# Summing the two partition halves of the edge logs on TensorE instead of on ScalarE, GpSimd and VectorE

## The chip, the cores and the metric

The kernel runs on one core of one Trainium2 chip. The metric is device time in microseconds of one execution, given as the median of three. The core has five engines that work in parallel, each through its own queue in order: TensorE (PE in the profile; PEld is its load of weights), VectorE (DVE), ScalarE (ACT), GpSimd (POOL), and SyncE (SP), which here starts the transfers. Semaphores tie them together. [...]

## What is computed

Two layers on 64 graphs of 128 nodes with 64 features. The first weighs neighbours by a small network on each entry of the adjacency matrix; the second is a Chebyshev graph convolution with four terms. Each ends in a residual and a layer norm. Cut to what matters:

```python
def L0(x, distances, W1, b1, W2, b2):            # distances = adj, 64 x 128 x 128
    centers = 0.1 * jnp.arange(150)
    e_k = jnp.exp(-10.0 * (distances[..., None] - centers) ** 2)
    h = ssp(e_k @ W1 + b1)                       # ssp(v) = softplus(v) - log 2
    w_l = ssp(h @ W2 + b2)                       # one vector of 64 per edge
    return jnp.sum(x[:, :, None, :] * w_l, axis=2)

def L1(x, graph, weight, bias):                  # L: graph Laplacian of adj
    T0, T1 = I, L;  T2 = 2 L T1 - T0;  T3 = 2 L T2 - T1
    return sum(T_k @ x @ weight[k] for k in range(4)) + bias

x = layernorm(x + L0(x, adj, ...))
x = layernorm(x + L1(x, adj, ...))
```

## The kernel before

Layer 0 needs, for every node, the sum of softplus over its edges, that is, the log of a product of (1 + exp). Most entries of `adj` are zero, so the first three quarters of the kernel sort the entries of each row, keep the largest ones (`CAPS`), and send them in 72 units of 1024 edges through TensorE, ScalarE and VectorE. VectorE gathers the products in `PR`; ScalarE takes their logs (`logs`, L370) into `LNP`, which is a view of `V`: 64 graphs, and for each a matrix of 128 partitions by 128 nodes. A partition holds one feature for one half of the neighbours, so partitions p and 64 + p must still be added. A flag says whether the kept entries sufficed; it is read back on every engine, and a general path is skipped.

Then comes the tail, which the change is in. The graphs go through it in 8 groups of 8 (`GROUPS`, `GR`). Per group g, in the order of the data:

- `fold(g)` on TensorE turns each graph's logs so that nodes lie on partitions. Before, it is eight transposes through `QF`, a view of the PSUM tile `Z0` whose 128 columns per graph hold both halves side by side. The halves are then added with the constant `C1` (the share of the empty edges): ScalarE copies the first half into `half` (`copy_half`, L418; both `half` and `v2` are views of `stage`), GpSimd adds `C1` (`half_sums`, L1097, into `v2`), VectorE adds the second half (in `start1`, L961, into `v`). For group 0 VectorE does GpSimd's part as well (L956).
- `start1(g)` on VectorE goes on: times `X` (L963), row sum (L921), subtract the mean into `xc1` (L922). ScalarE squares (`squares1`, L430), VectorE sums the squares (L972), ScalarE takes the inverse root (`root1`, L435 and L438), VectorE scales to `x1s` (L982). GpSimd prepares the residual `xb` (L1107 and L1113).
- `transpose_x1(g)` (L661) on TensorE; ScalarE copies the result (`copy_x1t`, L412).
- `make_b3`, `make_b2`, `make_b1`, `make_result` on TensorE: the four terms (`term`). `make_b3` is four matmuls with the weights `wl`; each of the others is four steps of one such matmul and two with the Laplacian `LT`. ScalarE copies `Q3` (L424) and `Q2` (L450), VectorE makes `b1s` (L977).
- `start2` (L944, L921, L922), `squares2` (L457), `variance2` (L928), `root2` and `finish` (L933): the second layer norm. SyncE writes the result out.

Every engine has its order written out by hand, as a pipeline over groups. One trip of TensorE's loop is `transpose_x1(g)`, `fold(g + 2)`, `make_b1(g - 1)`, `make_b3(g)`, `make_result(g - 1)`, `make_b2(g)`. On ScalarE it is `copy_x1t(g)`, `root2(g - 2)`, `copy_half(g + 2)`, `copy_b3(g)`, `squares1(g + 2)`, `copy_b2(g)`, `root1(g + 2)`, `squares2(g - 1)`. On VectorE it is L972, `variance2`, L977, L982, `start1(g + 2)`, `finish`, `start2(g - 1)`. Ahead of the loop TensorE does `fold(0)`, ten matmuls on zeros, `fold(1)`, fifteen more, and the first group's transposes.

Of the kernel before, what the change touches and what calls it, by code (L numbers as in the profile page):

```python
# [6 lines left out]
B, N, F = 64, 128, 64  # L7
# [15 lines left out]
GROUPS = B // 8  # L23
# [44 lines left out]
GR = 8  # L68
# [18 lines left out]
def build(nc, x, adj, W1, b1, W2, b2, WL, biasL, c_e, c_f, out):  # L87
# [5 lines left out]
    with ctx:  # L93
        def sb(name, shape, dt=f32):
            return ctx.enter_context(nc.sbuf_tensor(name, shape, dt))
# [24 lines left out]
        ce = sb("ce", [128, KCH * UB * 128], mybir.dt.uint16)  # L120
        cf = sb("cf", [128, 1 + 128 + 128])
        identb = sb("identb", [128, 128], bf16)
# [30 lines left out]
        def small(buf, k, n=1):  # L153
# [13 lines left out]
        v3 = PR[:, 0:4, :].rearrange("p k n -> p (k n)").rearrange("p (b c) -> p b c", b=GR)  # L167
        stf = stage[:, :, :, :].rearrange("p k g i -> p (k g i)")
        half, v2 = small(stf, 0), small(stf, 1)
        sm = sb("sm", [128, 2, GR])  # L170
# [6 lines left out]
        ident = cf[:, 1:129]  # L177
        ncap = cf[:, 129:257]
        e0, t0, h0, tq, phi0 = (cols[:, n:n + 1] for n in range(5))
        adj_o = adj.rearrange("b (o r i) j -> b o r i j", r=OCT, i=2)  # L180
# [11 lines left out]

        QF = Z0[:, :].rearrange("p (b a c) -> p b a c", b=GR, a=2)
        QT = Z1[:, 0:512].rearrange("p (b i) -> p b i", b=GR // 2)
# [7 lines left out]
                   s_z1 s_t s_h s_z2 s_y s_p s_run s_mx s_gath s_split s_ptt s_pt s_deg s_d s_stage s_ltt  # L202
                   s_ltev s_lt s_chk s_flp s_fl s_lnp s_fold s_x1 s_xt s_xte s_o s_fin s_out s_ch s_gch s_hf
                   s_u1 s_xbp s_sq1 s_sq2 s_vs1 s_vs2 s_rs1 s_rs2 s_xc1 s_xc2 s_q3 s_b3c s_b2c s_wl2 s_l2
                   s_l1 s_l0 s_b1v s_sf s_wl s_dz g_load g_d g_split g_tr g_pt g_arg g_e g_z g_zb g_sp g_ab
# [93 lines left out]
        def _(act):  # L299
# [113 lines left out]

            def copy_half(g):
                act.wait_ge(S["s_fold"], g + 1)
                if g >= 2:
                    act.wait_ge(S["s_u1"], g)
                nc.scalar.activation(half, QF[:, :, 0, :], ACT.Copy).then_inc(S["s_hf"], 1)  # L418

            def copy_b3(g):  # L420
# [39 lines left out]
            squares1(0)  # L460
            copy_half(1)
            root1(0)
# [3 lines left out]
            root1(1)  # L466
            copy_half(2)
            copy_b2(0)
            squares1(2)
            for g in range(1, GROUPS + 1):  # L470
                if g < GROUPS:
                    copy_x1t(g)
                if g == 1:
                    root1(2)
                else:
                    root2(g - 2)
                if g + 2 < GROUPS:
                    copy_half(g + 2)
                if g < GROUPS:
                    copy_b3(g)  # L480
                if g + 2 < GROUPS:
                    squares1(g + 2)
                if g < GROUPS:
                    copy_b2(g)
                if g + 2 < GROUPS:
                    root1(g + 2)
                squares2(g - 1)
# [6 lines left out]
        def _(pe):  # L494
# [143 lines left out]
            def fold(g):  # L638

                if g >= 1:  # L640
                    pe.wait_ge(S["s_sf"], g)
                if g >= 2:
                    pe.wait_ge(S["s_hf"], g - 1)
                for b in range(GR):
                    last = nc.tensor.transpose(QF[:, b, :, :].rearrange("p a c -> p (a c)"), LNP[:, GR * g + b, :],
                                               ident)
                last.then_inc(S["s_fold"], 1)
# [61 lines left out]
        def _(dve):  # L709
# [241 lines left out]
            def start1(g):  # L951

                if g == 0:

                    dve.wait_ge(S["s_fold"], 1)
                    V_.tensor_tensor(v2, QF[:, :, 0, :], C1[:, :].unsqueeze(1).broadcast_to(wide), ALU.add)\  # L956
                        .then_inc(S["s_u1"], 1)
                else:
                    dve.wait_ge(S["s_xc1"], g)
                dve.wait_ge(S["s_u1"], g + 1)  # L960
                V_.tensor_tensor(v, QF[:, :, 1, :], v2, ALU.add).then_inc(S["s_sf"], 1)  # L961
                dve.wait_ge(S["s_sf"], g + 1)
# [34 lines left out]
        def _(pool):  # L997
# [94 lines left out]

            def half_sums(g):

                pool.wait_ge(S["s_hf"], g)
                pool.wait_ge(S["s_sf"], g)
                G.tensor_tensor(v2, half, C1[:, :].unsqueeze(1).broadcast_to([128, GR, F]), ALU.add)\  # L1097
                    .then_inc(S["s_u1"], 1)

            for g in range(-2, GROUPS + 2):  # L1100
                k = g % 2
                if 1 <= g + 2 < GROUPS:
                    half_sums(g + 2)
                if 0 <= g - 1 < GROUPS:
# [19 lines left out]
def _constants():  # L1124
# [10 lines left out]
    for n in range(3):  # L1135
        bits[ONES + n] = _bf16_bits(rest)
        rest = rest - (bits[ONES + n].astype(np.uint32) << 16).view(np.float32)
    cf = np.zeros((128, 1 + 128 + 128), np.float32)
    cf[:, 0] = -0.1 * (np.arange(128) % 64).astype(np.float64) ** 2
    cf[:, 1:129] = np.eye(128)  # L1140
    cf[:, 129:257] = N - np.repeat(np.array(CAPS), 2)
    return bits.reshape(KROWS, -1), cf

# [17 lines left out]
```

## Time and profile before

| | us |
|---|---|
| median of three runs (lowest, highest) | 443.17 (440.32, 444.44) |
| span of the profiled execution | 440.2 |
| TensorE busy over the span | 401.0 (91%) |
| ScalarE busy | 335.1 (76%) |
| VectorE busy | 293.5 (67%) |
| GpSimd busy | 161.6 (37%) |
| flag copied on VectorE; first pass of `fold(0)` | at 329.29; at 334.96 |
| last instruction (L933) begins | at 437.39 |

The profile is of one execution, with times from the start of its span. A row of a timeline gives start, duration, engine, line, operation, the tiles written and read, and in brackets the idle time of the engine just before, with what ended it; x8 means that eight instructions of the kind are merged into the row, so its duration runs from the first one's start to the last one's end, and passes overlap the next row's. An f32 matmul stands as two instructions, each with its own weight load; a transpose stands as one. Helpers' lines are those of the helper: all matmuls written with `mm` have L496.

### The profile page before, as it was taken

The numbers are of one execution on the slowest core, as the hardware profiler recorded it, in microseconds if no ns is written. First come the engines' busy times: TensorE is split into PE (matmuls) and PEld (weight loads), VectorE is DVE, ScalarE is ACT, GpSimd is POOL, SyncE is SP. The second block draws the span as 40 slices with busy tenths as digits, with TensorE's granted clock in tenths as the row PEclk, the third lists the DMA queues.
The fourth block names the chain that finished last, engine by engine and source line by source line (L and its number), as shares of the span: only waits on it lengthen the run. The fifth ranks groups of instructions, "written<-read, shape, count | busy, mean of one in ns | idle before, by whom it ended". The sixth has DMA issues, their size and how long they took to land.

```text
span 440.2 us, 5509 instructions
## 1 busy us (share of the span) xinstructions
PE 401.0 (91%) x1644; PEld 223.5 (51%) x1646; DVE 293.5 (67%) x717; ACT 335.1 (76%) x384; POOL 161.6 (37%) x246
## 2 busy tenths in 40 slices
PE   2899999999999999999999999999645899999893
PEld 0334444444444444444444444444213699998893
DVE  4979999999999985444444446436243687777534
ACT  1379999999999999999999999999990433333321
POOL 2030994845461462570560500602100333334220
PEclk9689999999999999999999999999886999999997
DMA  6999600000000000000000000000000000111112
GB/s 132 224 266 266 135 26 0 1 1 0 0 2 0 0 1 1 0 1 1 0 0 0 1 1 0 1 0 1 0 0 3 2 0 15 27 27 25 31 25 48
DMA packets 29112, 13.94 MB, mean 32 GB/s; under 512 B 10328, under 2 KB 28888, under 8 KB 29086
## 3 DMA queue, kind: packets, MB, share of 16 engines
q1 hardware_dynamic: 29086, 13.60, 14.3%
q8 instruction: 15, 0.25, 0.2%
q14 instruction: 11, 0.09, 0.1%
HBM read 11.50 MB, written 2.10 MB: 31 GB/s over the span
## 4 chain that ended last, share of the span: by engine, by line
PE 51%; DVE 20%; issue 14%; ACT 9%; POOL 3%; DMA 1%; SPq 0%; DVEq 0%; ACTq 0%; POOLq 0%
PE Z L496 47%; DVE PR L863 6%; DVE SRT L736 3%; DVE V L733 3%; DVE junk L835 2%; ACT t L327 2%; ACT y L337 2%; POOL y L1113 2%; PE PM L496 2%; DVE deg L830 2%; ACT V L370 2%; ACT h L331 1%; DMA V<-in_adj 1%; PE PM L555 1%; POOL stage L1097 1%
## 5 line engine op out<-in xcount | busy, mean ns | idle before, releaser
L863 DVE SCALAR_TENSOR_TENSOR PR<-y,PR 128x128 f32<-128x128 f32 (+6 forms) x120 | 98.4, 820 | 78.4 <-ACT y L337 76.4
L496 PE MATMUL Z<-e,w1bd 128*128 128x512 f32 x288 | 140.8, 612 | 2.8 <-ACT t L327 2.8
L496 PE MATMUL Z<-h,w2bd 128*128 128x512 f32 x288 | 137.3, 600 | 3.3 <-ACT y L337 3.3
L496 PEld LDWEIGHTS Z<-h,w2bd 128*128 128x128 f32 x288 | 54.9, 191 | 73.7 <-issue 73.6
L337 ACT ACTIVATE y<-Z,b2p 128x1024 f32<-128x1024 f32 x72 | 80.2, 1114 | 11.3 <-PE Z L496 9.1
L327 ACT ACTIVATE t<-Z,b1c 128x1024 f32<-128x1024 f32 x72 | 80.2, 1114 | 4.2 <-PE Z L496 4.1
L496 PEld LDWEIGHTS Z<-e,w1bd 128*128 128x128 f32 x288 | 52.9, 193 | 56.3 <-issue 50.6
L321 ACT ACTIVATE e<-Z 128x1024 f32<-128x1024 f32 x72 | 73.0, 1014 | 4.0 <-PE Z L496 4.0
L331 ACT ACTIVATE h<-t 128x1024 f32<-128x1024 f32 x72 | 75.4, 1048 | 0.0
L1029 POOL TENSOR_TENSOR stage<-LT,dinv 128x512 f32<-128x512 f32 x16 | 17.5, 1100 | 82.8 <-PE PM L555 82.8
L496 PE MATMUL Z<-PT,ce 99*128 99x512 bf16 x144 | 44.0, 387 | 1.3 <-ACT e L321 1.0
L736 DVE MAX8 SRT<-V 128x8 f32<-128x128 f32 x166 | 39.4, 283 | 7.5 <-DMA V<-in_adj 5.4
L496 PE MATMUL Z<-wl,h 128*128 128x128 f32 x196 | 38.3, 297 | 5.6 <-ACT h L412 3.6
L1040 POOL TENSOR_TENSOR LT<-LT,ie 128x512 f32<-128x512 f32 x16 | 22.6, 1415 | 55.7 <-DVE LT L766 55.1
L430 ACT ACTIVATE t<-e 128x512 f32<-128x512 f32 x8 | 5.0, 630 | 34.8 <-DVE e L922 34.8
L496 PEld LDWEIGHTS Z<-wl,h 128*128 128x128 f32 x196 | 27.8, 192 | 7.5 <-ACT h L412 4.7
L1097 POOL TENSOR_TENSOR stage<-stage,C 128x512 f32<-128x512 f32 x7 | 8.9, 1272 | 60.6 <-ACT stage L418 60.6
L219 POOL COPY D<-SRT 128x16 f32<-128x16 f32 (+6 forms) x80 | 18.2, 278 | 34.6 <-DVE SRT L736 34.5
L496 PEld LDWEIGHTS Z<-PT,ce 99*128 99x128 bf16 x144 | 13.9, 101 | 28.6 <-issue 22.0
L733 DVE MATCH_REPLACE8 V<-SRT,V 128x128 f32<-128x128 f32 x102 | 27.4, 276 | 0.0
L496 PE MATMUL Z<-blank 128*128 128x512 bf16 x40 | 13.5, 498 | 12.5 <-DVE SRT L736 8.8
L1037 POOL TENSOR_TENSOR ie<-ident,enz 128x512 f32<-128x512 f32 x16 | 19.0, 1187 | 0.7
(132 smaller groups left out, 462.6 us busy)
## 6 DMA issues: line engine op xcount, KB each, us to landing
V<-in_adj SPq DMA_DIRECT2D x16, 256.0 KB, 5.5
LT<-in_adj SPq DMA_DIRECT2D x8, 512.0 KB, 7.5
out_y<-X SPq DMA_DIRECT2D x7, 256.0 KB, 2.6
ce<-in_c_e SPq DMA_DIRECT2D x1, 396.0 KB
out_y<-X SPq DMA_DIRECT2D x2, 128.0 KB, 1.9
ce<-in_c_e SPq DMA_DIRECT2D x1, 198.0 KB
cf<-in_c_f SPq DMA_DIRECT2D x1, 128.5 KB
wl<-in_WL SPq DMA_DIRECT2D x2, 64.0 KB
```

The source lines that it names most:

```text
L219: last = eng.tensor_copy(D[:, at:at + live, :], SRT[:, OCT * o:OCT * o + live, 2 * lev:2 * lev + 2])
L321: nc.scalar.activation(e[:, k, :], Z0[:, :], ACT.Exp).then_inc(S["s_e"], 1)
L327: nc.scalar.activation(t[:, :], Z1[:, :], ACT.Exp, bias=b1c[:, :]).then_inc(S["s_t"], 1)
L331: nc.scalar.activation(h[:, k, :], t[:, :], ACT.Ln, bias=1.0).then_inc(S["s_h"], 1)
L337: nc.scalar.activation(y[:, k, :], Z2[:, :], ACT.Exp, bias=b2p[:, :]).then_inc(S["s_y"], 1)
L496: return nc.tensor.matmul(o, w, r, start=start, stop=stop)
L733: mr = V_.match_replace(V[:, a, :], SRT[:, a, 8 * k - 8:8 * k], V[:, a, :], 0.0)
L736: last = V_.max(SRT[:, a, 8 * k:8 * k + 8], V[:, a, :])
L863: ins = V_.scalar_tensor_tensor(dst, src, 1.0, dst, ALU.add, ALU.mult)
L1029: G.tensor_tensor(stage[:, n % 2, :, :], LT[:, 4 * n:4 * n + 4, :], dinv2[:, 4 * n:4 * n + 4].unsqueeze(2).broadcast_to([128, 4, 128]), AL ...
L1037: link(G.tensor_tensor(ie[:, :, :], ident2[:, :].unsqueeze(1).broadcast_to([128, 4, 128]), enz[:, 4 * n:4 * n + 4].unsqueeze(2).broadcast_ ...
L1040: G.tensor_tensor(LT[:, 4 * n:4 * n + 4, :], LT[:, 4 * n:4 * n + 4, :], ie[:, :, :], ALU.add)\
```

## The change

`fold(g)` becomes eight matmuls: each graph's matrix of logs is the weight, and the moving operand is `both`, two 64x64 identities stacked (128 partitions by 64 columns), appended to the constants `cf`. The product is the turned matrix with its halves already added. `QF` now has 64 columns per graph, so that `Z0` holds two groups, one in each half. The ScalarE copy, the GpSimd add and, for group 0, one VectorE add are gone; `start1` adds `C1` straight from PSUM. The semaphores `s_hf` and `s_u1` are gone from the list of names, and `fold(g)` waits for the add of group g - 2.

```diff
--- before.py
+++ after.py
@@ -118,7 +118,7 @@
         y = sb("y", [128, 2, UC])
         junk = sb("junk", [128, UC])
         ce = sb("ce", [128, KCH * UB * 128], mybir.dt.uint16)
-        cf = sb("cf", [128, 1 + 128 + 128])
+        cf = sb("cf", [128, 1 + 128 + 128 + F])
         identb = sb("identb", [128, 128], bf16)
         ident2 = sb("ident2", [128, 128])
         w1bd = sb("w1bd", [128, KCH, 128])
@@ -165,8 +165,6 @@
         sq1, sq2 = small(t, 0), small(t, 1)
         v, b1s = small(junk, 0), small(junk, 1)
         v3 = PR[:, 0:4, :].rearrange("p k n -> p (k n)").rearrange("p (b c) -> p b c", b=GR)
-        stf = stage[:, :, :, :].rearrange("p k g i -> p (k g i)")
-        half, v2 = small(stf, 0), small(stf, 1)
         sm = sb("sm", [128, 2, GR])
         vs = sb("vs", [128, 2, GR])
         lnv = sb("lnv", [128, 2, GR])
@@ -176,6 +174,7 @@
         kbias = cf[:, 0:1]
         ident = cf[:, 1:129]
         ncap = cf[:, 129:257]
+        both = cf[:, 257:257 + F]
         e0, t0, h0, tq, phi0 = (cols[:, n:n + 1] for n in range(5))
         adj_o = adj.rearrange("b (o r i) j -> b o r i j", r=OCT, i=2)
         VG = PR[:, 0:OCT, :]
@@ -190,7 +189,7 @@
         PM = pb("PM", [128, 512])
 
 
-        QF = Z0[:, :].rearrange("p (b a c) -> p b a c", b=GR, a=2)
+        QF = Z0[:, :].rearrange("p (k b c) -> p k b c", k=2, b=GR)
         QT = Z1[:, 0:512].rearrange("p (b i) -> p b i", b=GR // 2)
         Q3 = Z1[:, 512:1024].rearrange("p (b c) -> p b c", b=GR)
         Q2 = Z2[:, 0:512].rearrange("p (b c) -> p b c", b=GR)
@@ -411,12 +410,6 @@
                 act.wait_ge(S["s_xt"], g + 1)
                 nc.scalar.activation(x1t[:, g % 2, :, :], QT, ACT.Copy).then_inc(S["s_xte"], 1)
 
-            def copy_half(g):
-                act.wait_ge(S["s_fold"], g + 1)
-                if g >= 2:
-                    act.wait_ge(S["s_u1"], g)
-                nc.scalar.activation(half, QF[:, :, 0, :], ACT.Copy).then_inc(S["s_hf"], 1)
-
             def copy_b3(g):
                 act.wait_ge(S["s_q3"], g + 1)
                 if g >= 2:
@@ -458,13 +451,11 @@
 
 
             squares1(0)
-            copy_half(1)
             root1(0)
             copy_x1t(0)
             copy_b3(0)
             squares1(1)
             root1(1)
-            copy_half(2)
             copy_b2(0)
             squares1(2)
             for g in range(1, GROUPS + 1):
@@ -474,8 +465,6 @@
                     root1(2)
                 else:
                     root2(g - 2)
-                if g + 2 < GROUPS:
-                    copy_half(g + 2)
                 if g < GROUPS:
                     copy_b3(g)
                 if g + 2 < GROUPS:
@@ -637,13 +626,10 @@
 
             def fold(g):
 
-                if g >= 1:
-                    pe.wait_ge(S["s_sf"], g)
                 if g >= 2:
-                    pe.wait_ge(S["s_hf"], g - 1)
+                    pe.wait_ge(S["s_sf"], g - 1)
                 for b in range(GR):
-                    last = nc.tensor.transpose(QF[:, b, :, :].rearrange("p a c -> p (a c)"), LNP[:, GR * g + b, :],
-                                               ident)
+                    last = mm(QF[:, g % 2, b, :], LNP[:, GR * g + b, :], both)
                 last.then_inc(S["s_fold"], 1)
 
             def term(o, g, w, what, lo=0, hi=GR):
@@ -950,15 +936,11 @@
 
             def start1(g):
 
-                if g == 0:
-
-                    dve.wait_ge(S["s_fold"], 1)
-                    V_.tensor_tensor(v2, QF[:, :, 0, :], C1[:, :].unsqueeze(1).broadcast_to(wide), ALU.add)\
-                        .then_inc(S["s_u1"], 1)
-                else:
+                dve.wait_ge(S["s_fold"], g + 1)
+                if g:
                     dve.wait_ge(S["s_xc1"], g)
-                dve.wait_ge(S["s_u1"], g + 1)
-                V_.tensor_tensor(v, QF[:, :, 1, :], v2, ALU.add).then_inc(S["s_sf"], 1)
+                V_.tensor_tensor(v, QF[:, g % 2, :, :], C1[:, :].unsqueeze(1).broadcast_to(wide), ALU.add)\
+                    .then_inc(S["s_sf"], 1)
                 dve.wait_ge(S["s_sf"], g + 1)
                 link(V_.tensor_tensor(v, v, X[:, GR * g:GR * g + GR, :], ALU.mult))
                 if g >= 1:
@@ -1090,17 +1072,8 @@
                     third_parts(G, *views).then_inc(S["g_split"], 1)
                 pool.wait_ge(S["g_done"], 1)
 
-            def half_sums(g):
-
-                pool.wait_ge(S["s_hf"], g)
-                pool.wait_ge(S["s_sf"], g)
-                G.tensor_tensor(v2, half, C1[:, :].unsqueeze(1).broadcast_to([128, GR, F]), ALU.add)\
-                    .then_inc(S["s_u1"], 1)
-
             for g in range(-2, GROUPS + 2):
                 k = g % 2
-                if 1 <= g + 2 < GROUPS:
-                    half_sums(g + 2)
                 if 0 <= g - 1 < GROUPS:
                     pool.wait_ge(S["s_b2c"], g)
                     pool.wait_ge(S["s_xbp"], g)
@@ -1135,10 +1108,11 @@
     for n in range(3):
         bits[ONES + n] = _bf16_bits(rest)
         rest = rest - (bits[ONES + n].astype(np.uint32) << 16).view(np.float32)
-    cf = np.zeros((128, 1 + 128 + 128), np.float32)
+    cf = np.zeros((128, 1 + 128 + 128 + F), np.float32)
     cf[:, 0] = -0.1 * (np.arange(128) % 64).astype(np.float64) ** 2
     cf[:, 1:129] = np.eye(128)
     cf[:, 129:257] = N - np.repeat(np.array(CAPS), 2)
+    cf[:, 257:] = np.tile(np.eye(F), (2, 1))
     return bits.reshape(KROWS, -1), cf
 
 
```

On TensorE, the first trip of the loop before, from the end of `make_b1(0)` to the beginning of `make_b3(1)` (Z is `Z0` to `Z2`, `cf,V` is the fold, `cf,h` the transposes of x1, `wl,h` the matmuls with the weights, `y,LT` those with the Laplacian):

```order
L496 MATMUL Z<-wl,h 128x128
L496 MATMUL Z<-y,LT 128x64 x2
L661 MATMUL Z<-cf,h 128x128 [waits s_x1]
L661 MATMUL Z<-cf,h 128x128 x3
L645 MATMUL Z<-cf,V 128x128 [waits s_hf,s_sf]
L645 MATMUL Z<-cf,V 128x128 x7
L496 MATMUL Z<-wl,h 128x128 [waits s_xte]
L496 MATMUL Z<-wl,h 128x128 x3
```

The same place now:

```order
L485 MATMUL Z<-wl,h 128x128
L485 MATMUL Z<-y,LT 128x64 x2
L647 MATMUL Z<-cf,h 128x128 [waits s_x1]
L647 MATMUL Z<-cf,h 128x128 x3
L485 MATMUL Z<-cf,V 128x64 [waits s_sf]
L485 MATMUL Z<-cf,V 128x64 x7
L485 MATMUL Z<-wl,h 128x128 [waits s_xte]
L485 MATMUL Z<-wl,h 128x128 x3
```

The fold keeps its place between the transposes of x1 and the next `make_b3`. Its eight instructions are matmuls with 64 columns instead of transposes with 128, and they wait for `s_sf` alone.

On VectorE, from one group's sums of squares to the next group's `start1` (Z is `Z1` or `Z2` in the row with e, `Z0` in the one below; C is `C1`), before:

```order
L972 TENSOR_REDUCE vs<-t 128x8 [waits s_sq1]
L928 TENSOR_REDUCE vs<-t 128x8 [waits s_sq2]
L977 TENSOR_TENSOR junk<-Z,e 128x512 [waits s_l1]
L982 TENSOR_TENSOR h<-e,rs 128x512 [waits s_xbp,s_rs1]
L961 TENSOR_TENSOR junk<-Z,stage 128x512 [waits s_u1,s_xc1]
L963 TENSOR_TENSOR junk<-junk,X 128x512 [waits s_sf]
L921 TENSOR_REDUCE sm<-junk 128x8 [waits s_x1,s_ch]
L922 SCALAR_TENSOR_TENSOR e<-sm,junk 128x512 [waits s_ch]
```

And now:

```order
L954 TENSOR_REDUCE vs<-t 128x8 [waits s_sq1]
L914 TENSOR_REDUCE vs<-t 128x8 [waits s_sq2]
L959 TENSOR_TENSOR junk<-Z,e 128x512 [waits s_l1]
L964 TENSOR_TENSOR h<-e,rs 128x512 [waits s_xbp,s_rs1]
L942 TENSOR_TENSOR junk<-Z,C 128x512 [waits s_xc1,s_fold]
L945 TENSOR_TENSOR junk<-junk,X 128x512 [waits s_sf]
L907 TENSOR_REDUCE sm<-junk 128x8 [waits s_x1,s_ch]
L908 SCALAR_TENSOR_TENSOR e<-sm,junk 128x512 [waits s_ch]
```

No instruction moves. The first add of `start1` reads `C1` where it read `stage`, and waits for `s_fold` where it waited for GpSimd's `s_u1`.

On ScalarE, one trip of the loop, before:

```order
L450 ACTIVATE y<-Z 128x512 [waits s_xb,s_l2]
L435 ACTIVATE lnv<-vs,epsc 128x8 [waits s_vs1]
L438 ACTIVATE rs<-lnv 128x8 [waits s_lv1]
L457 ACTIVATE t<-e 128x512 [waits s_vs2,s_xc2]
L412 ACTIVATE h<-Z 128x512 [waits s_xt]
L435 ACTIVATE lnv<-vs,epsc 128x8 [waits s_vs2]
L438 ACTIVATE rs<-lnv 128x8 [waits s_lv2]
L418 ACTIVATE stage<-Z 128x512 [waits s_u1,s_fold]
L424 ACTIVATE e<-Z 128x512 [waits s_b1v,s_q3]
```

And now:

```order
L443 ACTIVATE y<-Z 128x512 [waits s_xb,s_l2]
L428 ACTIVATE lnv<-vs,epsc 128x8 [waits s_vs1]
L431 ACTIVATE rs<-lnv 128x8 [waits s_lv1]
L450 ACTIVATE t<-e 128x512 [waits s_vs2,s_xc2]
L411 ACTIVATE h<-Z 128x512 [waits s_xt]
L428 ACTIVATE lnv<-vs,epsc 128x8 [waits s_vs2]
L431 ACTIVATE rs<-lnv 128x8 [waits s_lv2]
L417 ACTIVATE e<-Z 128x512 [waits s_b1v,s_q3]
```

The copy of the half between the second root and the copy of `Q3` is gone. On GpSimd the adds L1097 ahead of each pair of L1107 and L1113 are gone in the same way.

## Rows read from the trace of the kernel before

**Rows 1.** Busy time of the engines in one stretch of the tail.
```profile
core 0: us, PE busy (x) PEld busy (x) DVE busy (x) ACT busy (x) POOL busy (x), PEclk, DMA share, GB/s
378.00:389.00 11.00, 10.49 (x96) 10.35 (x94) 8.38 (x13) 4.26 (x12) 4.17 (x3) 1.00 0.11 25
```

**Rows 2.** Timeline of weight loads (PEld), one trip of the loop: start, duration.
```profile
365.87 0.97 PEld L496 LDWEIGHTS Z<-wl,h 128*128 128x128 f32 x8
366.76 0.30 PEld L496 LDWEIGHTS PM<-wl,h 128*128 128x128 f32 x2
...
372.06 0.48 PEld L661 LDWEIGHTS Z<-cf,h 128*128 128x128 f32 x4
372.51 0.90 PEld L645 LDWEIGHTS Z<-cf,V 128*128 128x128 f32 x8
373.38 0.30 PEld L496 LDWEIGHTS Z<-wl,h 128*128 128x128 f32 x2
373.61 0.53 PEld L496 LDWEIGHTS Z<-y,LT 128*128 128x128 f32 x4
374.05 0.30 PEld L496 LDWEIGHTS Z<-wl,h 128*128 128x128 f32 x2
...
376.79 0.97 PEld L496 LDWEIGHTS Z<-wl,h 128*128 128x128 f32 x8 [0.65 <-ACT h L412]
```

**Rows 3.** Timeline of VectorE over one period.
```profile
374.48 0.68 DVE L972 TENSOR_REDUCE vs<-t 128x8 f32<-128x512 f32 x1
376.29 0.69 DVE L928 TENSOR_REDUCE vs<-t 128x8 f32<-128x512 f32 x1 [1.13 <-ACT t L457]
...
377.49 0.68 DVE L982 TENSOR_TENSOR h<-e,rs 128x512 f32<-128x512 f32 x1
379.48 0.69 DVE L961 TENSOR_TENSOR junk<-Z,stage 128x512 f32<-128x512 f32 x1 [1.31 <-POOL stage L1097]
...
385.40 0.68 DVE L972 TENSOR_REDUCE vs<-t 128x8 f32<-128x512 f32 x1
```

**Rows 4.** Timeline of ScalarE in the same period.
```profile
375.19 0.30 ACT L435 ACTIVATE lnv<-vs,epsc 128x8 f32<-128x8 f32 x1 [2.13 <-DVE vs L972]
...
376.16 0.58 ACT L412 ACTIVATE h<-Z 128x512 f32<-128x512 f32 x1
```

**Rows 5.** Timeline of GpSimd in the same period.
```profile
378.11 1.27 POOL L1097 TENSOR_TENSOR stage<-stage,C 128x512 f32<-128x512 f32 x1 [6.75 <-ACT stage L418]
```

**Rows 6.** Timeline of TensorE's passes ahead of the loop.
```profile
334.96 1.97 PE L645 MATMUL Z<-cf,V 128*128 128x128 f32 x8 [5.71 <-issue]
337.15 3.27 PE L496 MATMUL Z<-blank 128*128 128x512 bf16 x9 [0.22 <-issue]
340.26 1.04 PE L645 MATMUL Z<-cf,V 128*128 128x128 f32 x8
...
344.37 0.60 PE L661 MATMUL Z<-cf,h 128*128 128x128 f32 x4
```

**Rows 7.** Busy time in two short stretches; granted clock third from last.
```profile
339.00:339.50 0.50, 0.50 (x3) 0.16 (x2) 0.47 (x2) 0.00 (x0) 0.00 (x0) 0.50 0.00 0
...
339.50:340.00 0.50, 0.50 (x3) 0.20 (x2) 0.47 (x2) 0.00 (x0) 0.00 (x0) 1.00 0.00 0
```

**Rows 8.** Timeline of weight loads, ahead of other groups' `make_b3` and `make_b1`.
```profile
354.14 0.90 PEld L645 LDWEIGHTS Z<-cf,V 128*128 128x128 f32 x8
355.53 0.97 PEld L496 LDWEIGHTS Z<-wl,h 128*128 128x128 f32 x8 [0.49 <-ACT h L412]
...
398.63 0.97 PEld L496 LDWEIGHTS Z<-wl,h 128*128 128x128 f32 x8 [0.65 <-ACT h L412]
...
405.88 0.30 PEld L496 LDWEIGHTS Z<-wl,h 128*128 128x128 f32 x2 [0.57 <-ACT y L450]
...
409.94 0.97 PEld L496 LDWEIGHTS Z<-wl,h 128*128 128x128 f32 x8 [1.31 <-ACT h L412]
```

**Rows 9.** One of the DMA issues (KB each, us to landing), and VectorE's first use of `cf`.
```profile
V<-in_adj SPq DMA_DIRECT2D x16, 256.0 KB, 5.5
...
12.06 0.22 DVE L748 CAST identb<-cf 128x128 bf16<-128x128 f32 x1
```

More of the change, by code:

```diff
@@ L202, in build @@
                    s_z1 s_t s_h s_z2 s_y s_p s_run s_mx s_gath s_split s_ptt s_pt s_deg s_d s_stage s_ltt
-                   s_ltev s_lt s_chk s_flp s_fl s_lnp s_fold s_x1 s_xt s_xte s_o s_fin s_out s_ch s_gch s_hf
-                   s_u1 s_xbp s_sq1 s_sq2 s_vs1 s_vs2 s_rs1 s_rs2 s_xc1 s_xc2 s_q3 s_b3c s_b2c s_wl2 s_l2
+                   s_ltev s_lt s_chk s_flp s_fl s_lnp s_fold s_x1 s_xt s_xte s_o s_fin s_out s_ch s_gch
+                   s_xbp s_sq1 s_sq2 s_vs1 s_vs2 s_rs1 s_rs2 s_xc1 s_xc2 s_q3 s_b3c s_b2c s_wl2 s_l2
                    s_l1 s_l0 s_b1v s_sf s_wl s_dz g_load g_d g_split g_tr g_pt g_arg g_e g_z g_zb g_sp g_ab
```

## The prediction, made before the changed kernel was run

> **What bounds the kernel now.** The change touches only the last quarter of the program, after the flag has been read back at 329 us. I looked first at the table of busy time by stretch: in an 11 us stretch of that tail TensorE is busy 10.49 us at a granted clock of 1.00 (2.4 GHz), VectorE 8.4, ScalarE 4.3 and GpSimd 4.2 [rows 1]. TensorE looks like the bound, but it isn't quite. The timeline of weight loads gives one trip round the loop over groups, piece by piece [rows 2]. Loads are the better ruler, since each pass of a matmul has one, and where no wait is named they follow each other at an even step. The pieces: `make_b3` 365.87 to 366.76, 0.89 us; `make_result` and `make_b2` to 372.06, 5.30; `transpose_x1` to 372.51, 0.45; `fold` to 373.38, 0.87; `make_b1`, four steps of 0.67 (373.38 to 374.05), 2.68. Together 10.19 us. But `make_b3` starts at 365.87 and 376.79, 10.92 apart. So TensorE loses 0.73 us a trip, and the load at 376.79 names whom it waited for: ScalarE's copy of the transposed x1 (L412).
>
> Why that copy is late is read from the VectorE timeline [rows 3]. L972 at 374.48, L928 at 376.29 (it waited 1.13 for ScalarE), L982 at 377.49, then 1.31 idle for GpSimd's L1097, L961 at 379.48, and L972 again at 385.40. The steps 1.81 + 1.20 + 1.99 + 5.92 make 10.92: this is a closed ring, and its length is the period. ScalarE's part: L435 waits 2.13 for L972 and L412 stands behind it in the queue, 0.97 later [rows 4]. GpSimd's part: L1097 starts at 378.11, released by the ScalarE copy L418, and takes 1.27 [rows 5]. So the period is set by a ring through VectorE, ScalarE and GpSimd, and TensorE is 0.73 us shorter than it.
>
> **What the change does to each part.** (1) *The ring loses its detour.* Copy L418 and the add L1097 go, and `start1` needs only `fold`, which is finished one trip earlier. The start of L961 then follows L982 at the spacing of independent adds: L928 to L982 is two of them in 1.20, so 0.60 instead of 1.99. Ring: 1.81 + 1.20 + 0.60 + 5.92 = 9.53 us. L961 itself stays one VectorE add of 128x512 from PSUM; only its second operand changes. For group 0 one such add goes away, but TensorE is what is waited for there (below).
>
> (2) *`fold` becomes dearer.* A transpose is one pass: eight loads in `fold`. A plain f32 matmul is two: `make_b1` writes two matmuls with LT in each step, and the row at 373.61 counts four loads for them [rows 2]. So `fold` goes from 8 to 16 load-and-pass pairs. The same shape is in the trace, 128x128 weights and 64 columns: a step of two passes with 128 columns and four with 64 takes 0.67, 0.112 each, and `make_b3`, eight passes with 128 columns, takes 0.89, 0.111 each. Transposes: 0.87 / 8 = 0.109. The price doesn't depend on the columns, so halving them from 128 to 64 saves nothing. 16 x 0.111 = 1.78 for 0.87: **+0.91 us a fold, 8 folds, +7.3 us**. Bounds: no row has sixteen such passes in line. The nearest rows give 16 x 0.109 = 1.74 and 16 x 0.112 = 1.79, so 7.0 to 7.4 for eight; far below lies only a second pass that comes free (a rival), far above nothing in the rows. The Trainium skill, in "TensorE: Matmul & The Clock Gate", section Terms, gives the transpose mode as four times faster for f32. On 0.87 that would make a fold 3.48, and the sum +20.9 - 4.2 = +16.7, if the columns counted for nothing. The rows show a factor of two for a matmul (0.22 against 0.109), and by them the sum stays as it is.
>
> (3) *The first two folds* run in the prologue, between warm-up matmuls on zeros: `fold(0)` 334.96, ten warm-ups, `fold(1)` 340.26, fifteen warm-ups, transposes at 344.37 with no idle time named before them [rows 6]. So TensorE's own queue sets the time here, and every addition counts. The granted clock is 0.50 until 339.5 and 1.00 after [rows 7]. `fold(0)` at half clock costs twice as much extra, 1.82, but this pushes warm-ups past 339.5 to where they run twice as fast, which gives half of it back. With the rise at the same moment the sum for `fold(0)` is again 0.91. x1 is ready for the transposes anyway: its chain starts 1.8 later and loses one add (L956) of 0.72.
>
> (4) *What TensorE regains.* With a trip of 10.19 - 0.87 + 1.78 = 11.10 us against a ring of 9.53, TensorE becomes the bound and its waits for L412 go. They were: before `make_b3(1)`, 354.14 + 0.87 to 355.53, 0.52; before `make_b3(2)`, 365.87 - 355.53 - 10.19 = 0.15; before the next three, (398.63 - 365.87) - 3 x 10.19 = 2.19; before `make_b3(6)`, 409.94 - 405.88 - 2.68 = 1.38 [rows 2, 8]. Sum **-4.2 us**. The wait of 0.57 at 405.88 stays: there is no `fold` in that trip, and nothing else lies between `make_b2` and its copy. The tightest place is that same trip: from the end of `make_b1`, VectorE takes 0.3 (an estimate for the pass to drain) + 0.60 + 0.60 + 5.92 to L972, then 2.31 (374.48 to 376.79) to `make_b3`, 9.73 in all; TensorE needs 0.89 + 5.30 + 0.45 + 0.57 + 2.68 = 9.89. It fits by 0.16.
>
> (5) *Costed at nothing.* Seven ScalarE copies and seven GpSimd adds go from engines that are busy 4.3 of 11 us; that is already in (1). The semaphore `s_hf` goes, and `fold(g)` waits for the add of group g-2 instead of g-1, which is long done, as Z0 now holds two groups. The constant transfer grows by 64 floats a partition, 32 KB, ahead of the weights on SP's queue. What hides it: the first users of those constants start at 12.06 without any idle time. What it costs without that cover: 256 KB land in 5.5, so 0.7 us at most if all of it were in front of something [rows 9].
>
> **Sum.** +7.3 - 4.2 = **+3.0 us** (before rounding 7.28 - 4.24 = 3.04). The profiled execution's span of 440.2 would become 443.2. That span is 3.0 under the median of the three timed runs, 443.17, and the sum is put on the median: **446.2 us**, +0.7%.
>
> **The rivals.**
> *The passes hide each other (the faster side).* Were the second pass with the same weights free, `fold` would keep its 0.87, TensorE's trip stay 10.19, still over the ring's 9.53, and only the 4.2 us be regained: 439.0. It decides from a fold under 0.87 + 4.24 / 8 = 1.40 us, 0.087 a pass. Against it: all f32 passes in the rows step at 0.109 to 0.112, and each has its own weight load.
> *Another wait takes the place of the one removed.* If `make_b3` still waits as long, because L412 stands behind L435 and L457 on ScalarE and those behind L972, nothing is regained and the whole 7.3 is paid: 450.4. Against it: the ring has 1.57 us to spare in every trip with a fold. For it: 0.16 in the trip without one.
> *The clock rises earlier.* The rise came 4.5 us after the first transpose and 2.4 after the first warm-up. If the matmuls of `fold(0)` bring it where the transposes didn't, it would come up to 2 us sooner, the length of `fold(0)` (334.96 to 336.93 [rows 6]). Half of that is gained: +2.0 instead of +3.0, 445.2. The rows can't tell, since the clock rose while warm-ups ran. The Trainium skill, in the same page's Part 4 (PE-mode transpose), says that the clock doesn't come up under transposes; by that the sum would be this rival's.
> *A fold of four times the transposes' price.* 3.48 us a fold and TensorE's waits gone: 440.2 + 16.7, on the median 459.9. For it speaks only the factor named above; against it that two passes take 0.22 in the steps of `make_b1`.
>
> **How the numbers follow.** Chances: forecast 0.70, clock earlier 0.12, another wait 0.10, hidden passes 0.06, fourfold price 0.02. The forecast's own range is 443.7 to 448.7: the prices of a pass move it by 0.3 at most, losing the 0.16 margin or a later clock rise by up to one, and the three runs of before lie 2 us either way of their middle. The range for all, 442.3 to 450.2, leaves out the hidden passes, the fourfold price, half of the other-wait case, and the edges. About 1% (4.4 us) is what a measurement of this kernel can tell from no change. Slower by more than that: the forecast's upper end (0.11), the other wait (0.10) and the fourfold price (0.02), 0.23. Faster: only hidden passes with some luck, 0.06. Within: 0.71.
>
> **What would show it.** Right: `fold` shows 16 f32 passes with 64 columns in 1.7 to 1.8 us, `make_b3` starts 11.1 apart for groups 2 to 5 without a wait named before it, the VectorE add after L982 starts without idle time and VectorE idles elsewhere in the trip (about 1.6 us more, before L977, for `make_b1`). The transposes of x1 of group 0 come 1.8 us later. Wrong: `make_b3` still waits for ScalarE; `fold` steps under 0.09 a pass; the clock rises at another distance from the first fold; or the trip is over 11.3.

## The result, and the profile after

The changed kernel takes 445.1 us (median of 16 runs, 443.76 to 447.26), the kernel before 441.02 (16 runs, 440.21 to 444.44). The ratio is **1.0085, 95% interval 1.0065 to 1.0105**: slower by 2.9 to 4.6 us. The middle of that lies within the 1% that the prediction named as the bound, its upper end just beyond. The forecast was 446.2, +0.7%. The profiled execution's span is 442.8 us, 2.6 more than before.

The rows that answer to [rows 2], weight loads over more than a trip of TensorE's loop in the changed kernel:

```profile
368.88 0.97 PEld L485 LDWEIGHTS Z<-wl,h 128*128 128x128 f32 x8
...
375.19 0.48 PEld L647 LDWEIGHTS Z<-cf,h 128*128 128x128 f32 x4
375.63 1.86 PEld L485 LDWEIGHTS Z<-cf,V 128*128 128x128 f32 x16
377.42 0.30 PEld L485 LDWEIGHTS Z<-wl,h 128*128 128x128 f32 x2
...
380.10 0.97 PEld L485 LDWEIGHTS Z<-wl,h 128*128 128x128 f32 x8
381.10 0.30 PEld L485 LDWEIGHTS PM<-wl,h 128*128 128x128 f32 x2
...
391.31 0.97 PEld L485 LDWEIGHTS Z<-wl,h 128*128 128x128 f32 x8
```

`fold` now takes 375.63 to 377.42, 1.79 us for 16 passes, where it took 0.87. `make_b3` starts at 368.88, 380.10 and 391.31, 11.2 apart, and no row names a wait: ScalarE's copy, which held it at 376.79 in [rows 2] and before the other groups in [rows 8], is early. TensorE is the bound now. The busy time of the same stretch as in [rows 1] says so too: TensorE fills all 11 us, and the other three do less than before.

```profile
core 0: us, PE busy (x) PEld busy (x) DVE busy (x) ACT busy (x) POOL busy (x), PEclk, DMA share, GB/s
378.00:389.00 11.00, 11.00 (x100) 10.97 (x100) 7.61 (x13) 3.64 (x10) 2.29 (x3) 1.00 0.10 24
```

VectorE, which waited 1.31 us for GpSimd in [rows 3], now waits for TensorE's `make_b1` instead, and its add of `start1` (L942) follows at the spacing of independent operations:

```profile
380.35 0.69 DVE L959 TENSOR_TENSOR junk<-Z,e 128x512 f32<-128x512 f32 x1 [2.09 <-PE Z L485]
380.96 0.68 DVE L964 TENSOR_TENSOR h<-e,rs 128x512 f32<-128x512 f32 x1
381.56 0.68 DVE L942 TENSOR_TENSOR junk<-Z,C 128x512 f32<-128x512 f32 x1
...
386.98 0.68 DVE L954 TENSOR_REDUCE vs<-t 128x8 f32<-128x512 f32 x1
```

What stands ahead of the loop answers to [rows 6] and [rows 7]; first TensorE's passes, then two short stretches with the granted clock third from last:

```profile
332.76 3.68 PE L485 MATMUL Z<-cf,V 128*128 128x64 f32 x16 [5.83 <-issue]
336.66 3.91 PE L485 MATMUL Z<-blank 128*128 128x512 bf16 x9 [0.22 <-issue]
340.41 1.90 PE L485 MATMUL Z<-cf,V 128*128 128x64 f32 x16
...
345.38 0.60 PE L647 MATMUL Z<-cf,h 128*128 128x128 f32 x4
```

```profile
340.00:340.30 0.30, 0.30 (x2) 0.22 (x1) 0.13 (x1) 0.14 (x1) 0.00 (x0) 0.50 0.00 0
340.40:340.80 0.40, 0.40 (x5) 0.39 (x4) 0.40 (x1) 0.00 (x0) 0.00 (x0) 1.00 0.00 0
```

The clock rose at 340.3, 7.5 us after the first pass of the first fold; before it was 4.5 [rows 6, 7]. From that first pass to the end the tail takes 442.8 - 332.8 = 110.0 us against 440.2 - 335.0 = 105.2, +4.8. The span shows only +2.6 because the changed kernel's profiled execution came to this point 2.2 us sooner. The change has no part in that: of the eleven experiments below, nine came to it between 332.4 and 333.0 and the others at 333.9 and 336.5, with either fold.

### The profile page after: what moved, and what is told of

Read it like the earlier page. It is cut to its first block, busy times and chain, and to the rows that moved or that the text cites. A ratio compares the mean times of both kernels' runs of the same rounds, so it can differ in the third digit from the quotient of the medians.

```text
span 442.8 us, 5603 instructions
## 1 busy us (share of the span) xinstructions
PE 404.8 (91%) x1708; PEld 230.5 (52%) x1710; DVE 291.0 (66%) x716; ACT 331.9 (75%) x377; POOL 151.3 (34%) x239
## 4 chain that ended last, share of the span: by engine, by line
PE 63%; DVE 21%; ACT 8%; issue 6%; DMA 1%; SPq 0%; DVEq 0%; ACTq 0%
PE Z L485 56%; DVE PR L849 5%; PE PM L485 5%; DVE SRT L722 5%; DVE V L719 4%; DVE junk L821 2%; ACT V L369 2%; DVE deg L816 2%; ACT h L330 2%; ACT y L336 2%; ACT t L326 1%; DMA V<-in_adj 1%; PE PM L544 1%; PE PTPf L537 1%; PE Z L647 1%
## 5 line engine op out<-in xcount | busy, mean ns | idle before, releaser
L485 PE MATMUL Z<-e,w1bd 128*128 128x512 f32 x288 | 138.6, 603 | 3.3 <-ACT t L326 3.3
L485 PE MATMUL Z<-h,w2bd 128*128 128x512 f32 x288 | 135.6, 593 | 3.8 <-ACT y L336 3.8
L1011 POOL TENSOR_TENSOR stage<-LT,dinv 128x512 f32<-128x512 f32 x16 | 16.6, 1041 | 83.1 <-PE PM L544 83.1
L1080 POOL TENSOR_TENSOR y<-y 128x512 f32<-128x512 f32 x8 | 10.2, 1270 | 68.2 <-ACT y L443 68.2
L485 PE MATMUL Z<-blank 128*128 128x512 bf16 x40 | 14.6, 532 | 12.3 <-DVE SRT L722 8.7
L485 PE MATMUL Z<-cf,V 128*128 128x64 f32 x128 | 17.0, 291 | 5.8 <-issue 5.8
```

The source lines that it names most:

```text
L485: return nc.tensor.matmul(o, w, r, start=start, stop=stop)
L1011: G.tensor_tensor(stage[:, n % 2, :, :], LT[:, 4 * n:4 * n + 4, :], dinv2[:, 4 * n:4 * n + 4].unsqueeze(2).broadcast_to([128, 4, 128]), AL ...
L1080: G.tensor_tensor(xb[:, 1 - k, :, :], xb[:, 1 - k, :, :], b2s[:, 1 - k, :, :], ALU.subtract)\
```

## The experiments

Two theories stood at the start. **A**, the prediction's: TensorE pays for the second pass of each fold, the ring through VectorE, ScalarE and GpSimd had cost 4.2 us, and both show wherever one is changed without the other. **C**, its rival: the loss sits somewhere else in the changed kernel (clock, layout), and the ring is worth little. B, G, K and L are named where they come up.

**Both adds on VectorE, transposes kept** (the kernel before, changed):

```diff
 def start1(g):
-    if g == 0:
-        dve.wait_ge(S["s_fold"], 1)
-        V_.tensor_tensor(v2, QF[:, :, 0, :], C1..., ALU.add)
-    else:
+    dve.wait_ge(S["s_fold"], g + 1)
+    if g:
         dve.wait_ge(S["s_xc1"], g)
+    V_.tensor_tensor(v2, QF[:, :, 0, :], C1..., ALU.add)      # copy_half and half_sums are gone
```

> The kernel before, with both adds on VectorE in every group, as it does them for group 0: transposes stay, the ScalarE copy and the GpSimd add go. Theory A (the change lost only by the second pass in each fold, and won by the ring): ring 9.53 + 0.72 = 10.25 against TensorE's 10.19, a period of 10.2 to 10.3, 3.7 to 4.2 us less than before, ratio 0.991. Theory C (the ring's shortening is worth nothing, the changed kernel's loss sits elsewhere): ratio 1.000.

Ratio **0.9919** [0.9895, 0.9943], 437.8 us, as A has it. `make_b3` starts 10.3 apart and doesn't wait, except for group 1 (and for group 0, by 0.92 us, as before and after the change):

```profile
355.34 0.97 PEld L492 LDWEIGHTS Z<-wl,h 128*128 128x128 f32 x8 [0.75 <-ACT h L412]
...
386.13 0.97 PEld L492 LDWEIGHTS Z<-wl,h 128*128 128x128 f32 x8
396.43 0.97 PEld L492 LDWEIGHTS Z<-wl,h 128*128 128x128 f32 x8
```

So the ring was worth what A says, and an add of 0.72 us on VectorE is a cheaper way out of it than a pass on TensorE. This kernel beats both the kernel before and the changed one.

**One pass a fold in the changed kernel:**

```diff
-    last = mm(QF[:, g % 2, b, :], LNP[:, GR * g + b, :], both)
+    last = nc.tensor.transpose(QF[:, g % 2, b, :], LNP[0:64, GR * g + b, :], ident[0:64, 0:64])
```

> The changed kernel with one pass a fold: a transpose of the first 64 partitions stands in for the matmul, so the second half of the neighbours is left out of the sums. Theory A: a fold costs 0.9 instead of 1.8, the trip 10.2, TensorE still without waits: 4.2 us less than before, ratio 0.990, and about 8 us less than the changed kernel. Theory C: the time stays within 1 us of the changed kernel's.

Ratio 0.9896 [0.9875, 0.9917], 435.97 us: 5 us under before and, as 1.0085 / 0.9896 = 1.019, 8.3 under the changed kernel. The loads of the fold, and the next one, in one trip:

```profile
379.68 0.58 PEld L632 LDWEIGHTS Z<-cf,V 64*128 64x128 f32 x8 [0.17 <-issue]
380.32 0.30 PEld L485 LDWEIGHTS Z<-wl,h 128*128 128x128 f32 x2
```

With the second passes gone the change would have won: they are the greater part of the loss, and C as the whole cause falls here. The stand-in isn't exactly one pass of the changed kernel, though. Its fold takes 0.64 us (379.68 to 380.32) where 0.9 was forecast, with 0.17 idle ahead of it; and its clock rose 4.0 us after the first pass, not 7.5. So some of the 8.3 is the clock, which C named, and which is taken up below.

**Transposes issued twice** (the kernel before):

```diff
-    for b in range(GR):
+    for b in [b for b in range(GR) for _ in range(2)]:
         last = nc.tensor.transpose(QF[:, b, :, :]..., LNP[:, GR * g + b, :], ident)
```

> The kernel before, with every transpose of a fold issued twice: 16 passes a fold as in the changed kernel, the detour stays. Theory A (the passes on TensorE's queue are the cost): 8 x 0.87 = +7.0, less the 4.2 of waits that they now fill, +2.8 us, ratio 1.006, make_b3 11.1 apart with no wait worth naming, nearly the changed kernel's own time. Theory C (the loss comes from something else in the changed kernel, such as the clock under f32 matmuls or the 64-column layout): ratio under 1.003 or over 1.012.

Ratio 1.0113 [1.0092, 1.0133], +5.0 us where A gave +2.8: A's number missed, and nearer to C's bound of 1.012 than to A's 1.006. The trace shows where. The loop is A's: `make_b3` 11.17 apart without a wait. From the first pass to the end the tail takes 442.9 - 333.0 = 109.9 us, 4.7 over the kernel before, so 1.9 over A's sum. Of these, 1.3 lie at one place: the wait before `make_b3` of group 6, which A's sum has as regained, stayed at its full 1.31.

```profile
378.98 0.97 PEld L496 LDWEIGHTS Z<-wl,h 128*128 128x128 f32 x8
...
390.15 0.97 PEld L496 LDWEIGHTS Z<-wl,h 128*128 128x128 f32 x8
...
412.65 0.97 PEld L496 LDWEIGHTS Z<-wl,h 128*128 128x128 f32 x8 [1.31 <-ACT h L412]
```

In the trip before that wait one VectorE operation takes 1.79 us that took 0.68 in [rows 3], and a GpSimd one had begun 0.04 us before it. The next kernels show what such a meeting does.

```profile
402.15 1.27 POOL L1097 TENSOR_TENSOR stage<-stage,C 128x512 f32<-128x512 f32 x1 [6.75 <-ACT stage L418]
402.19 1.79 DVE L982 TENSOR_TENSOR h<-e,rs 128x512 f32<-128x512 f32 x1
```

**The copy of the half earlier in ScalarE's queue** (the kernel before, nothing else changed):

```diff
     if g == 1:
+        copy_half(3)
         root1(2)
     else:
         root2(g - 2)
-    if g + 2 < GROUPS:
-        copy_half(g + 2)
...
     copy_b2(g)
+    if g + 3 < GROUPS:
+        copy_half(g + 3)
     if g + 2 < GROUPS:
         root1(g + 2)                       # and copy_half(2) goes ahead of root1(1)
```

> The kernel before, with the copy of the half moved forward in ScalarE's queue (ahead of root1 instead of behind root2); transposes, GpSimd's add and VectorE's adds stay. Theory A (the detour cost time by its place in the ring, not by its work): the ring shrinks under TensorE's 10.19 us a trip, VectorE no longer waits for GpSimd, make_b3 starts 10.2 apart and does not wait for ScalarE: 4.2 us less than before, ratio 0.990. Theory B (the detour's work, 0.6 us on ScalarE and 1.3 on GpSimd, is itself what the ring pays): only little of it goes, under 1 us, ratio 0.998 to 1.000.

Ratio 0.9953 [0.9936, 0.997], 438.62 us: half of what A gave, more than B did. The loop is A's again, 10.29 a trip without a wait, and again the wait before `make_b3` of group 6 stays. Two rows of the loop, then one of VectorE, one of GpSimd and one of the loads that show why:

```profile
373.33 0.97 PEld L497 LDWEIGHTS Z<-wl,h 128*128 128x128 f32 x8
...
383.62 0.97 PEld L497 LDWEIGHTS Z<-wl,h 128*128 128x128 f32 x8
...
401.23 1.79 DVE L923 SCALAR_TENSOR_TENSOR e<-sm,PR 128x512 f32<-128x512 f32 x1
...
401.21 1.27 POOL L1108 TENSOR_TENSOR y<-y 128x512 f32<-128x512 f32 x1 [5.25 <-ACT y L450]
...
405.25 0.97 PEld L497 LDWEIGHTS Z<-wl,h 128*128 128x128 f32 x8 [1.31 <-ACT h L412]
```

VectorE's subtraction of the mean (L923) takes 0.69 us elsewhere and 1.79 here, where GpSimd's subtraction started 0.02 us earlier. In the last trip GpSimd has no add of halves to do first, and so it meets L923; everything that TensorE then waits for is 1.1 late.

**The same, with GpSimd's subtraction for group 6 held back** (theory G: the meeting is the cause):

```diff
     pool.wait_ge(S["s_xbp"], g)
+    if g == GROUPS - 2:
+        pool.wait_ge(S["s_vs1"], GROUPS)
     G.tensor_tensor(xb[...], xb[...], b2s[...], ALU.subtract)
```

> The kernel of the copy moved forward, and GpSimd's subtraction for group 6 waits until VectorE has done the sums of squares of the last group, so that it no longer runs beside the subtraction of the mean in start2. Theory G (a VectorE operation that runs beside a GpSimd one takes up to 1.1 us longer, and this is why make_b3 of group 6 still waited 1.31 us): that operation takes 0.7 instead of 1.8 us, the wait falls under 0.3, ratio 0.992 to 0.993 instead of 0.9953. Rival (the wait has another cause): same ratio as without, 0.995.

```profile
401.13 0.69 DVE L923 SCALAR_TENSOR_TENSOR e<-sm,PR 128x512 f32<-128x512 f32 x1
...
402.59 1.27 POOL L1110 TENSOR_TENSOR y<-y 128x512 f32<-128x512 f32 x1 [6.74 <-DVE vs L973]
...
404.05 0.97 PEld L497 LDWEIGHTS Z<-wl,h 128*128 128x128 f32 x8 [0.22 <-ACT h L412]
```

L923 is back at 0.69 and the wait is 0.22. From the first pass of the first fold to the end the tail takes 101.7 us instead of 102.8 (434.3 - 332.6 and 435.5 - 332.7), with the clock rising 4.5 us after that pass in both. G is shown in the trace, in one profiled execution of each kernel. The timed runs don't show it: 0.9947 [0.9928, 0.9965] against 0.9953, where G forecast 0.992 to 0.993 and the rival 0.995; the intervals are wider than the 1.1 us in question. In the kernel with the transposes twice no such run was made, so that its wait has the same cause is argued from its two rows only. The Trainium skill, in "SBUF — State Buffer", section Terms, names the port pair that VectorE and GpSimd share, held by one of them for a whole instruction; the rows agree, a VectorE operation being 1.10 us longer beside a GpSimd one of 1.27.

**Copy of x1 first, for group 1** (on the kernel with both adds on VectorE):

```diff
     copy_b2(0)
+    copy_x1t(1)
     squares1(2)
```

> The kernel with both adds on VectorE, and ScalarE's copy of x1 of group 1 ahead of squares1 of group 2. Its predecessor still had a wait of 0.75 us before make_b3 of group 1, with ScalarE's copy named. If that copy was late only because squares1 stood ahead of it, the wait goes and the time falls by 0.5 to 0.75 us: ratio 0.990 instead of 0.992. If the copy waits for the transposes themselves: 0.992 again.

Ratio 0.9914 [0.9881, 0.9948], no difference that can be told from 0.9919. The wait before `make_b3(1)` went, so the copy had been late only because of `squares1`; but the time didn't fall as that theory had it, for one as long came 1.8 us after that `make_b3` began, before `make_result(0)`, for VectorE's `b1s`:

```profile
354.42 0.30 PEld L493 LDWEIGHTS PM<-wl,h 128*128 128x128 f32 x2 [0.87 <-DVE junk L970]
```

**128 columns instead of 64** in the fold of the changed kernel (`both` twice, side by side, one group in Z0):

```diff
-    both = cf[:, 257:257 + F]
+    both = cf[:, 257:257 + 2 * F]
...
-    last = mm(QF[:, g % 2, b, :], LNP[:, GR * g + b, :], both)
+    last = mm(QF[:, b, :, :].rearrange("p a c -> p (a c)"), LNP[:, GR * g + b, :], both)
```

> The changed kernel with a moving operand of 128 columns (the stacked identities twice, side by side), so each matmul writes the sum twice, and Z0 holds one group again. If a pass costs what its weight load costs, a fold at full clock still takes 1.78 to 1.80 us for 16 passes. If the 64 columns saved time, it takes visibly more, up to 3.5.

```profile
386.31 1.86 PEld L485 LDWEIGHTS Z<-cf,V 128*128 128x128 f32 x16
388.10 0.30 PEld L485 LDWEIGHTS Z<-wl,h 128*128 128x128 f32 x2
```

The load row reads 1.86 us and the next load starts 1.79 after it, both as with 64 columns. Halving the columns saved nothing; the single run took 444.2 us.

**The clock ahead of the loop.** The prediction's step 3 has the clock rise at the same moment in both kernels. The profiles say 4.5 and 7.5 us after the first pass. Theory K: the first fold's f32 passes hold it down. Theory L: chance. Three kernels issue 128 passes of one kind before the first warm-up.

```diff
+    for b in [b for _ in range(7) for b in range(GR)]:      # 15 for the transposes
+        mm(QF[:, 0, b, :], LNP[:, b, :], both)
     fold(0)
     keep_awake(10)
```

> The changed kernel with the matmuls of the first fold issued eight times (128 passes) before the first warm-up. Theory K (f32 passes of this kind don't bring the clock up; in the changed kernel it rose only in the warm-ups, 7.5 us after the first pass): the granted clock stays at 0.50 through all of them, 16 passes take 3.4 us, the first warm-up comes 27 us after the first pass. Theory L (it rises under them as it does under warm-ups, and the 7.5 us were chance): 1.00 after 4 to 8 us, the first warm-up after 17 to 21 us.

> The kernel before with the transposes of the first fold issued 16 times (128 passes) before the first warm-up. If transposes don't bring the clock up: 0.50 through all of them, 27 us to the first warm-up. If they do: 1.00 after 4 to 8 us, 17 to 21 us to the first warm-up.

> The kernel with 128 columns in the fold's moving operand, and the matmuls of its first fold issued eight times before the first warm-up. If f32 passes as such leave the clock at 0.50: 27 us of passes at 0.50, as with 64 columns. If it was the 64 columns: the clock rises within 4 to 8 us, as under the transposes, which have 128.

The f32 passes with 64 columns, then the busy time and clock over nearly all of them:

```profile
332.97 27.57 PE L485 MATMUL Z<-cf,V 128*128 128x64 f32 x128 [5.53 <-issue]
```

```profile
333.00:360.00 27.00, 27.00 (x127) 27.00 (x127) 0.00 (x0) 0.00 (x0) 0.00 (x0) 0.50 0.00 1
```

The transposes, 120 of the 128 in the first row, and the clock before and after it rose:

```profile
336.50 16.16 PE L685 MATMUL Z<-cf,V 128*128 128x128 f32 x120 [5.39 <-issue]
```

```profile
336.50:342.00 5.50, 5.50 (x26) 5.50 (x27) 0.00 (x0) 0.00 (x0) 0.00 (x0) 0.50 0.01 3
342.50:352.00 9.50, 9.50 (x90) 9.50 (x88) 0.00 (x0) 0.00 (x0) 0.00 (x0) 1.00 0.01 2
```

The f32 passes with 128 columns, and the clock around its rise:

```profile
332.39 16.40 PE L485 MATMUL Z<-cf,V 128*128 128x128 f32 x128 [5.83 <-issue]
```

```profile
335.90:336.20 0.30, 0.30 (x4) 0.30 (x3) 0.00 (x0) 0.00 (x0) 0.00 (x0) 0.50 0.00 0
336.40:336.80 0.40, 0.40 (x6) 0.40 (x6) 0.00 (x0) 0.00 (x0) 0.00 (x0) 1.00 0.00 0
```

Under the passes of the changed kernel's fold the clock stayed at 0.50 for all 27.6 us. Under transposes it rose within 6 us, and under f32 passes with 128 columns, which cost the same each at full clock, within 4. K holds, and for this form of pass only, as far as one execution of each kernel can show. L is not out altogether: in the eight kernels here whose first passes are transposes of whole matrices, the rise came between 4.0 us after the first of them (in the run below) and 5.9 (in the one with 128), so with a first fold of transposes it already varies by up to 2 us. The 7.5 of the changed kernel lies outside that spread. Why the columns matter to the clock, no run here shows. The rule of the Trainium skill that the prediction weighed ("TensorE: Matmul & The Clock Gate", Part 4) says the opposite of the transposes' rows, in which the clock rose with nothing but f32 transposes on TensorE; the measurement decides, and the sum that hung on the rule goes with it.

**What this is worth in the changed kernel**: its first fold by transposes, all others as they are.

```diff
-    fold(0)
+    for b in range(GR):
+        last = nc.tensor.transpose(Z0[:, 128 * b:128 * b + 128], LNP[:, b, :], ident)
+    last.then_inc(S["s_fold"], 1)
     keep_awake(10)
```

> The changed kernel with eight transposes in place of the first fold's matmuls; the halves of group 0 are not added, so its sums lack half of the neighbours. Step 3 of the prediction (the clock rises at the same moment either way): 0.9 us less than the changed kernel, ratio to before 1.006. Theory K (the first fold's f32 passes hold the clock down longer; in the two profiles it rose 4.5 us after the first pass of the fold before and 7.5 after): 0.9 plus up to 1.5, ratio 1.003 to 1.004, and the rise again 4 to 6 us after the first pass.

Ratio 1.0036 [1.0019, 1.0052], where the changed kernel has 1.0085: 0.49% or 2.2 us for this one fold: 0.9 by its passes, as step 3 works them out, and 1.3 more. That is K's forecast; step 3's 1.006 lies outside the interval. The passes and the clock:

```profile
332.55 1.97 PE L671 MATMUL Z<-cf,V 128*128 128x128 f32 x8 [5.76 <-issue]
```

```profile
336.00:336.50 0.50, 0.50 (x3) 0.21 (x2) 0.47 (x2) 0.00 (x0) 0.00 (x0) 0.50 0.00 0
336.60:337.00 0.40, 0.40 (x4) 0.16 (x2) 0.37 (x2) 0.00 (x0) 0.00 (x0) 1.00 0.00 0
```

It rises 4.0 us after the first pass again.

## Why the prediction was right, and where it was not

**Step 1, the ring's detour: right.** The spacing of L964 to L942 is 0.60, as put. The rest of the ring, L942 to L954, is 5.42 (381.56 to 386.98), not 5.92: two operations that took 0.95 and 0.92 while GpSimd's L1113 ran (L963 at 380.21 and L922 at 381.91 in the kernel before) are back at 0.69. That made the ring shorter still: VectorE idles 2.09 before L959, where the prediction had about 1.6.

**Step 2, the price of a fold: right.** 1.79 against 1.78. That the columns don't count is shown by the run with 128, and that the passes carry most of the loss by the run with one pass. The fourfold price and the free second pass are both out.

**Step 3, the first two folds: the mechanism was right, the clock's part was wrong.** The transposes of x1 still wait for nothing but TensorE's own queue. But "with the rise at the same moment the sum for `fold(0)` is again 0.91" failed: the rise came 3.0 us later after the first pass, and half of that is lost, 1.5. The transposes of x1 of group 0 come 345.38 - 332.76 = 12.6 us after the first pass, before it was 344.37 - 334.96 = 9.4 [rows 6], so +3.2 where the step gives 2 x 0.91 = 1.8. The rival "the clock rises earlier" had the sign the wrong way round; the forecast's own range allowed a later rise "by up to one". A rise at another distance from the first fold was among the prediction's signs of being wrong, and it came true.

**Step 4, what TensorE regains: right with one small term missing.** All the waits for ScalarE's copy that the step counts went, that of group 6 too. The wait of 0.48 in the same trip, for the copy of `make_b2`'s product, is the one that it said would stay (0.57 before):

```profile
409.78 0.30 PEld L485 LDWEIGHTS Z<-wl,h 128*128 128x128 f32 x2 [0.48 <-ACT y L443]
...
412.45 0.97 PEld L485 LDWEIGHTS Z<-wl,h 128*128 128x128 f32 x8
```

A trip is 11.21, not 11.10: `make_b3` takes 1.00 (380.10 to 381.10) where TensorE never waits, against 0.89 in [rows 2]. The 0.89 came from a trip in which it had just waited. In four trips, the three from group 2 to group 5 and the one from group 6 to group 7, this adds up to +0.4. That group 6's wait would go with a margin of 0.16 came out, but the two kernels in which it stayed show how thin this was: there a GpSimd operation began beside one of VectorE's. In the changed kernel every VectorE operation of this trip (402.78 to 411.22) takes 0.68 or 0.69 us; that no such meeting would come was no part of the step.

**The sum.** Predicted +3.0. From the first pass to the end the profiles differ by 4.8, which 3.0, 1.5 by the clock and 0.4 by the trips account for to 0.1. The predicted 3.0 lies in the measured 2.9 to 4.6 us, at its lower end; the medians differ by 4.1. What a typical run pays by the clock is 1.3, by the run with its first fold transposed, with an uncertainty of its own of about 1 us from the two intervals. That the forecast of 446.2 comes within 1.1 of the measured 445.1 is in part luck: the three runs that it started from had their median at 443.17, 2.15 over that of all sixteen, and the change was put about 1 us too small, so that two errors of opposite sign met. Step 5's transfer left no trace: the first users of the constants still start without idle time.

## What to carry to other kernels

A detour over three engines can cost more by the ring that it closes than by its work, and the cheapest cut is on the engine with time to spare: here one add of 0.72 us on VectorE, not a second f32 pass of 0.9 a fold on the engine that comes next in line. Before work is moved, take each engine's own length of a trip and look who is second; this kernel's TensorE was only 0.7 us a trip behind the ring, so no more than that of the 0.9 added to a trip could hide. Price an f32 matmul against a transpose by passes, not by columns, when each pass loads its own 128x128 weights (shown here for 64 and 128 columns).

## What the runs showed of the hardware that was not expected

- Under a stream of f32 passes with 64 columns and a weight load each, TensorE's granted clock stayed at 0.50 (1.2 GHz) for 27.6 us without a gap; under f32 passes with 128 columns it rose to 1.00 (2.4 GHz) 3.9 us after the first, and under transposes 5.9 after (one execution each).
- A VectorE operation on 128x512 from SBUF (L923), 0.69 us alone, took 1.79 when a GpSimd operation had begun 0.02 us before it. Not every operation suffers: in the kernel before, L963 and L922, which read two tiles from SBUF, took 0.95 and 0.92 beside GpSimd's L1113 (380.56 to 382.28), while the row sum L921 between them (381.19), which reads one, kept its 0.69, and so did L961 (379.48), which reads PSUM and one tile from SBUF, beside L1107 (379.33 to 380.60).
- A weight load of 128x128 f32 and its pass step at 0.11 us at full clock with 64 columns and with 128, and for a transpose alike.
